# A batched float32 product in three split products: doubling the moving operand in second halves, and moving the making of low x to GpSimd

**Profile.** How to read it: one execution, slowest core, us unless ns; L and a number is a source line. 1 busy time by engine, 2 the same in 40 slices (tenths; PEclk the granted TensorE clock), 3 DMA queues, 4 the chain that set the end, 5 groups by cost and what they waited for, 6 DMA issues and landing times.

```text
span 64.6 us, 1501 instructions
## 1 busy us (share of the span) xinstructions
PE 59.6 (92%) x645; PEld 55.2 (85%) x645; DVE 48.2 (75%) x36; ACT 47.8 (74%) x40; POOL 7.0 (11%) x17
## 2 busy tenths in 40 slices
PE   2999798999999999999999999999999999999900
PEld 0279496879888999999999999999999999999900
DVE  2108969999929989999999999969999992340300
ACT  2503847896979999999999799999679986006520
POOL 5500889500000000000000000000000000000000
PEclk9999999999999999999999999999999999999997
DMA  0799999999997039927999999999999239917493
GB/s 0 247 424 348 389 415 416 407 435 437 426 406 305 36 81 401 398 104 284 218 244 272 426 439 414 414 429 431 393 421 416 81 129 409 401 56 315 168 374 113
DMA packets 5334, 20.21 MB, mean 313 GB/s; under 512 B 592, under 2 KB 1104, under 8 KB 4432
## 3 DMA queue, kind: packets, MB, share of 16 engines
q1 hardware_dynamic: 5040, 19.89, 79.7%
q10 hardware_dynamic: 288, 0.23, 1.1%
HBM read 11.73 MB, written 8.39 MB: 312 GB/s over the span
## 4 chain that ended last, share of the span: by engine, by line
PE 88%; ACT 5%; issue 1%; DVE 0%
PE slots L433 20%; PE slots L432 20%; PE slots L431 20%; PE slots L451 12%; PE slots L332 9%; PE slots L440 4%; ACT w_raw L534 3%; PE slots L326 3%; ACT w_raw L516 2%; ACT weights L563 1%; DVE zeros L571 0%
## 5 line engine op out<-in xcount | busy, mean ns | idle before, releaser
L431 PE MATMUL slots<-x_hi,w_hi 128*128 128x256 f32 x112 | 31.4, 280 | 0.0
L432 PE MATMUL slots<-x_lo,w_hi 128*128 128x256 f32 x112 | 31.2, 279 | 0.0
L433 PE MATMUL slots<-x_hi,w_lo 128*128 128x256 f32 x112 | 31.2, 279 | 0.0
L431 PEld LDWEIGHTS slots<-x_hi,w_hi 128*128 128x128 f32 x112 | 21.1, 188 | 0.0
L432 PEld LDWEIGHTS slots<-x_lo,w_hi 128*128 128x128 f32 x112 | 21.1, 188 | 0.0
L433 PEld LDWEIGHTS slots<-x_hi,w_lo 128*128 128x128 f32 x112 | 21.1, 188 | 0.0
L589 DVE TENSOR_TENSOR x_lo<-x_ring,x_hi 128x2048 fp32r<-128x2048 f32 (+1 forms) x8 | 16.1, 2020 | 0.5 <-ACT x_hi L491 0.5
L491 ACT CAST x_hi<-x_ring 128x2048 fp32r<-128x2048 f32 (+1 forms) x8 | 13.5, 1694 | 1.3 <-DMA x_ring<-in_x 1.3
L511 ACT ACTIVATE weights<-slots,smalls 128x1024 f32<-128x1024 f32 x10 | 10.8, 1117 | 4.7 <-PE slots L433 4.7
L598 DVE TENSOR_TENSOR w_lo<-w_raw,w_hi 128x2048 fp32r<-128x2048 f32 x6 | 13.7, 2285 | 0.2 <-ACT w_hi L499 0.2
L499 ACT CAST w_hi<-w_raw 128x2048 fp32r<-128x2048 f32 x6 | 11.5, 1915 | 0.0
(11 more groups left out here) (25 smaller groups left out, 20.8 us busy)
## 6 DMA issues: line engine op xcount, KB each, us to landing
out<-weights SPq DMA_DIRECT2D x15, 512.0 KB, 4.8
x_ring<-in_x SPq DMA_DIRECT2D x7, 1024.0 KB, 9.6
x_ring<-in_first SPq DMA_DIRECT2D x6, 512.0 KB, 6.3
weights<-in_first SPq DMA_DIRECT2D x4, 256.0 KB, 5.6
out<-weights SPq DMA_DIRECT2D x1, 256.0 KB, 2.4
out<-weights SPq DMA_DIRECT2D x1, 128.0 KB, 2.3
out<-weights ACTq DMA_DIRECT2D x1, 128.0 KB, 2.1
smalls<-in_small ACTq DMA_DIRECT2D x1, 97.0 KB, 3.0
```

The source lines that it names most:

```text
L431: nc.tensor.matmul(dst, wh, xh, start=(k == 0), stop=False)
L432: nc.tensor.matmul(dst, wh, xl, start=False, stop=False)
L433: last = nc.tensor.matmul(dst, wl, xh, start=False, stop=(k == KC - 1))
```

**Old kernel.**

| What | Value |
|---|---|
| time, median of 2 runs | 66.57 us (66.3 to 66.83) |
| profiled execution, its own time | 66.35 us |
| its span in the trace | 64.6 us |
| granted TensorE clock, mean | 0.993 |
| PE busy | 59.6 us (92%), 645 matmuls |
| DVE busy | 48.2 us (75%) |
| ACT busy | 47.8 us (74%) |
| POOL busy | 7.0 us (11%), the last of it at 12.2 us |
| share of PE in the chain that ended last | 88% |
| DMA | 20.21 MB, mean 313 GB/s |

**Reference program.**

```python
# x (32, 256, 256), cond (32, 8), weight (8, 256, 256), mask (256, 256), bias (256,)
masked_w = weight * mask[None, :, :]
w_bot = jnp.einsum('bg,got->bot', cond, masked_w)
x = x + jnp.einsum('bnt,bot->bno', x, w_bot) + bias
```

**Patch.** In groups two to six (`DOUBLED`) the second half keeps its high-weight products with high x and with low x apart: high and low x now lie side by side in `x_both`, and one matmul of 512 columns fills a whole bank, high x in its first 256 columns, low x in its last 256. The low-weight product is added to the first 256 columns. A second half so takes four banks (slots 2 and 3) in place of two. ScalarE copies the last 256 columns of each bank with the bias to SBUF, in two pieces of two banks, and VectorE adds the first 256 columns to it. VectorE takes over the first halves of these groups. GpSimd makes low x for groups 3 to 7. Group 7 and the groups 0 and 1 are multiplied as before.

```diff
+PARTS = 2
+DOUBLED = range(2, GROUPS - 1)
...
-        x_hi = sb("x_hi", [P, RS, WIDE], F32R)
-        x_lo = sb("x_lo", [P, RS, WIDE], F32R)
+        x_both = sb("x_both", [P, RS, KC, NB, PARTS, N], F32R)
...
+        banks = slots[:].rearrange("p s (c f) -> p (s c) f", f=BANK)
...
         def product(g, h):
-            return slots[:, (1, 0, 3, 2)[(2 * g + h) % SLOTS], :]
+            if g < 2:
+                return slots[:, (1, 0, 3, 2)[2 * g + h], :]
+            assert g not in DOUBLED or h == 0
+            return slots[:, 2 if h else 1 - g % 2, :]
+
+        def in_parts(lo, hi, part):
+            return banks[:, NB + lo:NB + hi, part * N:(part + 1) * N]
...
@@ gpsimd
+            for g in range(3, GROUPS):
+
+                pool.wait_ge(x_hi_ready, g + 1)
+                nc.gpsimd.tensor_tensor(split_x(g, 1, 0, NB), raw_x(g, 0, NB), split_x(g, 0, 0, NB).bitcast(F32),
+                                        ALU.subtract).then_inc(x_lo_by_pool, 1)
...
@@ tensor, multiply_group
+                if g <= 2:
+                    pe.wait_ge(x_lo_ready, 1 if g == 1 else g + 1)
+                else:
+                    pe.wait_ge(x_lo_by_pool, g - 2)
...
+                    if g == 2 and h == 1:
+
+                        pe.wait_ge(out0_by_act, 2)
+                        pe.wait_ge(out1_by_act, 1)
...
+                        if g > DOUBLED[0] and h == 1 and b == 0:
+
+                            pe.wait_ge(summed, sums_of(g - 1, 0))
+                        if two and g > DOUBLED[0] and b == NB // 2:
+
+                            pe.wait_ge(summed, sums_of(g - 1, 1))
...
+                            if not two:
+                                nc.tensor.matmul(dst, wh, xh, start=(k == 0), stop=False)
+                                nc.tensor.matmul(dst, wh, xl, start=False, stop=False)
+                                last = nc.tensor.matmul(dst, wl, xh, start=False, stop=(k == KC - 1))
+                                continue
+                            both = x_both[:, g % RS, k, b].rearrange("p i n -> p (i n)")
+                            if k > 0:
+                                nc.tensor.matmul(dst[:, 0:N], wl, xh, start=False, stop=False)
+                            last = nc.tensor.matmul(dst, wh, both, start=(k == 0), stop=(k > 0))
+                            if k == 0:
+                                nc.tensor.matmul(dst[:, 0:N], wl, xh, start=False, stop=False)
+                        if two and b == 1:
+                            last.then_inc(half_ready, 1)
...
@@ scalar
+            def take_small(g, half):
+                lo = half * NB // 2
+                if half:
+
+                    act.wait_ge(products_ready, HO * (g + 1))
+                else:
+
+                    act.wait_ge(half_ready, g - DOUBLED[0] + 1)
+
+                    act.wait_ge(stored[(2 * g + 1) % SLOTS], 16 * (g // 2))
+                nc.scalar.activation(result_of(g, lo, lo + NB // 2), in_parts(lo, lo + NB // 2, 1), ACT.Identity,
+                                     bias=bias(1)).then_inc(small_by_act, 1)
+
             for g in range(1, GROUPS):
-                finish(g, 0, out0_by_act)
-                if g % 2 and g < GROUPS - 1:
+                if g in DOUBLED:
+                    take_small(g, 0)
+                    take_small(g, 1)
+                else:
+                    finish(g, 0, out0_by_act)
+                if g == 1:
                     finish(g, 1, out1_by_act)
                 if g + RS < GROUPS:
                     high_x(g + RS)
...
@@ vector
+            def add_large(g, half):
+                lo = half * NB // 2
+
+                dve.wait_ge(small_by_act, sums_of(g, half))
+                v = result_of(g, lo, lo + NB // 2)
+                nc.vector.tensor_tensor(v, in_parts(lo, lo + NB // 2, 0), v, ALU.add).then_inc(summed, 1)
...
-            finish(0)
-            for g in range(1, GROUPS - 1):
-                if g + 2 < GROUPS:
-                    low_x(g + 2)
-                if g % 2 == 0:
-                    finish(g)
+            finish(0, 1, out1_by_dve)
+            low_weights(3)
+            for g in DOUBLED:
+                finish(g, 0, out0_by_dve)
+                add_large(g, 0)
+                add_large(g, 1)
                 if g + 2 < GROUPS:
                     low_weights(g + 2)
```

More of the change, by code:

```diff
@@ L149, in conditional_residual @@
         x_lo_ready = sem("x_lo_ready")
+        x_lo_by_pool = sem("x_lo_by_pool")
         w_hi_ready = sem("w_hi_ready")
@@ L154, in conditional_residual @@
         products_ready = sem("products_ready")
+        half_ready = sem("half_ready")
+        small_by_act = sem("small_by_act")
+        summed = sem("summed")
         last_ready = sem("last_ready")
@@ L158, in conditional_residual @@
         out0_by_act = sem("out0_by_act")
+        out0_by_dve = sem("out0_by_dve")
         out1_by_act = sem("out1_by_act")
@@ L185, in part, with raw_x, split_x @@
             return v if h is None else v.rearrange("p b (k o) -> p b k o", k=KC)[:, :, :, h * P:(h + 1) * P]
-        def part_x(v, lo, hi):
-            return v.rearrange("p (k f) -> p k f", k=KC)[:, :, lo * N:hi * N]
+        def raw_x(g, lo, hi):
+            return x_ring[:, g % XS].rearrange("p (k b n) -> p k b n", k=KC, b=NB)[:, :, lo:hi]
+        def split_x(g, part, lo, hi):
+            return x_both[:, g % RS, :, lo:hi, part]
         def result(g, h):
@@ L194, in product, with result_of, sums_of @@
         def product(g, h):
-            return slots[:, (1, 0, 3, 2)[(2 * g + h) % SLOTS], :]
+            if g < 2:
[4 more added lines that the diff above has]
+            return banks[:, NB + lo:NB + hi, part * N:(part + 1) * N]
+        def result_of(g, lo, hi):
+            return result(g, 1).rearrange("p (b n) -> p b n", b=NB)[:, lo:hi]
+        def sums_of(g, half):
+            return 2 * (g - DOUBLED[0]) + half + 1
         def unit_slot(u, side):
@@ L208, in conditional_residual @@
         early = slots[:, 3, 0:BANK]
-        very_last = product(GROUPS - 2, 0)[:, 0:N]
+        very_last = slots[:, 3, 0:N]
         @block.sync
@@ L253, in _ @@
                     else:
-                        sp.wait_ge(x_lo_ready, g + 1)
+                        if g <= 2:
+                            sp.wait_ge(x_lo_ready, g + 1)
+                        else:
+                            sp.wait_ge(x_lo_by_pool, g - 2)
                     load_group(g + XS)
@@ L259, in _ @@
                     sp.wait_ge(early_by_act, 1)
-                sp.wait_ge(out0_by_act, g + 1)
+                if g in DOUBLED:
+                    sp.wait_ge(out0_by_dve, g - DOUBLED[0] + 1)
+                else:
+                    sp.wait_ge(out0_by_act, g + 1)
                 store(g, 0)
-                if g % 2:
-                    sp.wait_ge(out1_by_act, g // 2 + 1)
+                if g in DOUBLED:
+                    sp.wait_ge(summed, sums_of(g, 1))
+                elif g == 1:
+                    sp.wait_ge(out1_by_act, 1)
                 else:
-                    sp.wait_ge(out1_by_dve, g // 2 + 1)
+                    sp.wait_ge(out1_by_dve, 1)
                 store(g, 1)
-            sp.wait_ge(out0_by_act, GROUPS)
+            sp.wait_ge(out0_by_act, 3)
             store(GROUPS - 1, 0)
@@ L400, in multiply_group @@
             def multiply_group(g):
-                pe.wait_ge(x_lo_ready, 1 if g == 1 else g + 1)
+                if g <= 2:
+                    pe.wait_ge(x_lo_ready, 1 if g == 1 else g + 1)
+                else:
+                    pe.wait_ge(x_lo_by_pool, g - 2)
                 pe.wait_ge(w_lo_ready, 1 if g == 1 else g + len(pieces) - 1)
                 for h in range(HO):
[L406 to L414, removed]
+                    two = g in DOUBLED and h == 1
+                    if g == 2 and h == 0:
+                        pe.wait_ge(out0_by_act, 1)
+                    elif g == 3 and h == 0:
+                        pe.wait_ge(out1_by_dve, 1)
+                    elif g >= 4 and h == 0:
+                        pe.wait_ge(out0_by_dve, g - 3)
+                    if g == 2 and h == 1:
+                        pe.wait_ge(out0_by_act, 2)
+                        pe.wait_ge(out1_by_act, 1)
                     for b in range(NB):
-                        dst = product(g, h)[:, b * N:(b + 1) * N]
+                        dst = product(g, h)[:, b * N:(b + 1) * N] if not two else banks[:, NB + b]
                         if g == 1 and h == 0 and b == NB // 2:
@@ L423, in multiply_group @@
                             pe.wait_ge(w_lo_ready, len(pieces))
+                        if g > DOUBLED[0] and h == 1 and b == 0:
+                            pe.wait_ge(summed, sums_of(g - 1, 0))
+                        if two and g > DOUBLED[0] and b == NB // 2:
+                            pe.wait_ge(summed, sums_of(g - 1, 1))
                         if g == GROUPS - 1 and h == 1 and b == NB - 1:
-                            pe.wait_ge(out0_by_act, g)
```

(38 more changed lines are left out.)

**Estimate beforehand.** The prediction took TensorE's matmuls to bound the groups, at 5.6 us each. From 66.57 us it took 0.4 for merged matmuls and added 0.25 for the wait at group 2: about 66.4 us, range 65.6 to 68.0 us.

**After the run.** The edit cost 8.9% of the run time.

| | before | after |
|---|---|---|
| time, median | 66.92 us (10 runs, 66.25 to 67.27) | 73.06 us (11 runs, 72.25 to 74.09) |
| ratio after / before | | 1.0892, 95% interval 1.0829 to 1.0955 |
| profiled execution: time, span | 66.35 us, 64.6 us | 73.19 us, 71.1 us |
| last matmul starts | 61.20 us | 67.13 us |

The kernel is 8.9% slower. Some executions fall into a slower state of the chip, and the ratio compares only those that don't. The first page lines of the kernel after show where to look: GpSimd's busy time went from 7.0 to 37.4 us, and VectorE's rose from 48.2 to 56.5 us although it had five low x of 2.29 us, 11.4 us, less to make and took on only 8.9 us of copies and additions.

What follows compares the result with a forecast made beforehand.

Steps and rivals of the forecast that it cites:

- The estimate of 4.3 us for 2048 columns: GpSimd's low x per group, extended from 0.25 us for 32 columns and 0.70 for 256; inside the group's 5.6 us.
- The rival in the prediction: GpSimd's low x costs more or slows VectorE; 6.2 us a group paces the last groups, 68.3 us; over 2% slower 0.20.
- early slack of 1.1 us: Taken off the five times 0.6 us late for 68.3 us; the prediction states only tightest joints some 0.3 us early.
- The gain of 0.4 us from wide products: On TensorE, forty merges of two 256-column matmuls each save about 0.010 us: 0.4 us, at most 0.8 us.
- The one wait at group 2: Group 2's second half needs both copies of group 1, ending at 30.92 us; PE arrives about 30.7; costs 0.2 to 0.3 us once.
- The other lists: Work per group on VectorE, 4.9 us, and on ScalarE, 5.2 us, was to fit into TensorE's 5.6 us.
- the tail behind the last product: The time after the last product was to stay the same as in the kernel before.

**Why the prediction was wrong.**

**The main cause.** The prediction put low x on GpSimd beside VectorE's work as if both could run at once, each within TensorE's 5.6 us for a group. They can't: GpSimd's subtraction reads SBUF, VectorE's making of low weights reads two operands in SBUF, and whichever comes second waits for the end of the other. A group of four items then costs 4.5 + 2.15 = 6.65 us, and the group starts of the kernel after lie 6.65 us apart (41.59, 48.24, 54.88, 61.51). That takes 4.12 us at groups 4 to 7 and 0.28 at group 3 out of the 6.5 us between the two spans. It was shown from both sides: with this move alone put into the old kernel the time was 71.32 us, ratio 1.0738, and with either instruction cut to a quarter of its width in the new one the ratio fell from 1.0892 to 1.0202 (GpSimd's) and 1.0173 (VectorE's). They don't share the access at half speed either: with the move alone in the old kernel VectorE's 2.2 us of work was on record for 6.7 us, and with GpSimd's instruction cut into four pieces for 2.7 to 3.2 us.

**GpSimd's own time: near, and not enough.** The estimate of 4.3 us for 2048 columns was near: 4.63 us when little else was in its way. The Trainium skill, "GPSIMD Engine Reference", section "Elementwise — side-by-side cycle accounting", states 4497 ns for a `tensor_tensor` addition of 2048 float32 columns. The traces of this subtraction are close to it, 4.5 us from the end of VectorE's instruction to its own and 4.63 as recorded.

**The rival in the prediction named the right pair but not the size.** It said that GpSimd's low x might cost more than estimated or slow VectorE while both run, and put the time at 68.3 us with 6.2 us for a group. That sum takes an early slack of 1.1 us off its five times 0.6 us, which no row gives. A slowing while both run was there, but it was a wait of each for the other, at 6.65 us for a group, so the time lay well above that, and a chance of 0.20 for slower was too small. The step that failed was to test each engine's list against 5.6 us by itself (4.9 for VectorE, 4.3 for GpSimd) and not the sum of those instructions that need the same access. The old trace offered little warning: in its first phase GpSimd multiplied only beside VectorE instructions that read an operand from PSUM, which kept 1.2 us.

**The gain of 0.4 us from wide products: zero.** The prediction took the 0.010 us by which a product of 256 columns exceeds 0.107 as a fixed cost of each, which merging would save. Behind a wide product the next one started 0.235 us later, behind a narrow one 0.117: the excess grew with the columns, and the forty merged products saved nothing. With either subtraction cut to a quarter, a group still took 5.6 us on TensorE, as in the old kernel.

**The one wait at group 2: there, and mis-sized.** Group 2's second half takes four banks and so must wait for both of ScalarE's copies of group 1. The prediction had 0.2 to 0.3 us, with TensorE there about 0.2 us before the copies end. It was 0.54 us: TensorE was there 0.33 us before that end, the first product begins 0.14 us after it (31.70 to 31.84), and the one behind it comes 0.07 late.

**The other lists do fit, when nothing shares.** VectorE's 4.9 us per group and ScalarE's 5.2 us do fit under 5.6: with GpSimd's instruction short there was no gap at groups 3 to 7. With the doubled halves kept and low x given back to VectorE its list was 6.8 us and the time 72.08 us, ratio 1.0829, so the doubled halves could not have kept their low x there either.

**What stays open.** With either subtraction cut to a quarter the kernel was still 2.0 or 1.7% slower, 1.5 or 1.1 us. The wait at group 2 is 0.5 us of that. In the profiled executions of these two kernels group 1 also started 0.79 and 0.07 us later than in the old kernel's, and the tail behind the last product was 0.11 and 0.15 us longer, where the prediction had it the same; in the kernel with both subtractions whole it was 0.57 us longer. Why the loads landed later and the tail grew was not isolated.

**What to carry to other kernels.**

Before moving elementwise work to GpSimd, list VectorE's instructions with both inputs in SBUF and add their time to that of GpSimd's SBUF-reading instructions; it is this sum that must stay under the period of the bottleneck (here 6.65 against 5.6 us), not each engine's list. In a profile the exclusion looks like two slow instructions: compare the ends, not the lengths. Cutting GpSimd's instruction into four took VectorE's busy time from 56.5 to 49.9 us but left the sum, at 7.0 us for a group. And a small excess of a matmul over its columns is not a fixed cost until a second width has been measured.

**What the hardware showed that was not expected.**

- VectorE's subtraction of 2048 columns with both inputs in SBUF lasted 2.28 us alone. It was on record for 4.33 us when it came in the middle of GpSimd's subtraction, and for 6.7 us, in the kernel with the move alone, when it came as GpSimd began its work. VectorE's instruction on 1024 columns from PSUM kept its 1.27 us.
- Cutting GpSimd's instruction into four gave pieces of 1.26 us, with one of 3.35 us per group, and made the kernel slower, 74.32 us (ratio 1.1113 to the old kernel, against 1.0892 for the uncut one).
- Matmuls of these operands started 0.117 us apart at 256 columns and 0.235 us at 512, at a granted clock of 1.00 (2.4 GHz).
